# Scores by contractions of 64 rows, two heads at once, with the rotation's sums on GpSimd, in a fused cross-attention and feed-forward kernel

### What does this kernel compute?

```python
def _apply_rope(x, positions, max_wavelength=10000.0):
    ...
    x1, x2 = jnp.split(x, 2, axis=-1)
    return jnp.concatenate([x1 * cos - x2 * sin, x2 * cos + x1 * sin], axis=-1)

def _L0_xattn_ref(x, mem_seq, mem_mask, rms_scale, q_w, kv_w, out_w):
    ...
    q = jnp.einsum('BTD,NDH->BTNH', xn, q_w)
    kv = jnp.einsum('BSD,cKDH->cBSKH', mn, kv_w)
    k, v = (kv[0], kv[1])
    q = _apply_rope(q, q_pos) * HEAD_DIM ** (-0.5)
    k = _apply_rope(k, k_pos)
    q = q.reshape(B, T, NUM_KV, G, HEAD_DIM)
    logits = jnp.einsum('BTKGH,BSKH->BKGTS', q, k, preferred_element_type=jnp.float32)
    masked = jnp.where(mem_mask[:, None, None, None, :], logits, MASK_FILL)
    probs = jax.nn.softmax(masked, axis=-1).astype(x.dtype)
    enc = jnp.einsum('BKGTS,BSKH->BTKGH', probs, v).reshape(B, T, NUM_HEADS, HEAD_DIM)
    return jnp.einsum('BTNH,NHD->BTD', enc, out_w)

x = x + jnp.tanh(g_xattn[0]) * _L0_xattn_ref(_layernorm(x), ctx_1024, mask_BxS2_bk0, ...)
x = x + jnp.tanh(g_ffn[0]) * _L0_ffn_ref(_layernorm(x), w_gate, w_up, w_down)
```

### What does the change do?

- The query weights are laid out so that one query product gives the first 64 dimensions of two heads (even slots) and the next the second 64 dimensions of the same two heads (odd slots). VectorE still multiplies each by cosine and sine, into TQ.
- A new GpSimd function, `rotate`, subtracts and adds these products once for each pair of heads, which gives the rotated queries RQ: head 2k in partitions 0 to 63, head 2k+1 in partitions 64 to 127.
- The scores are then products of 64 rows, two heads in turn, each into its own bank; two tiles share a pair of banks and a call. The keys lie twice, once in each half of the partitions, and the mask goes in as 64 rows of 1/64 of the fill in either half.
- One row maximum covers both tiles and both banks.
- ScalarE does the exponentials first in a slot, before it normalises a row; the high part of the probabilities comes right after that. The maxima of a pair stand at the end of the slot that computes the scores. GpSimd normalises first, then rotates.
- The banks are dealt out anew: scores in 2, 3 and 4, 5; outputs in 7 and 6.

```diff
@@ -67,7 +67,8 @@
     es = ExitStack()
     with es:
         arena = es.enter_context(nc.sbuf_tensor("arena", [P, 207 * KB // 4], F32))
-        banks = [es.enter_context(nc.psum_tensor(f"bank{i}", [P, 512], F32)) for i in range(8)]
+        all_banks = es.enter_context(nc.psum_tensor("banks", [P, 8 * 512], F32))
+        banks = [all_banks[:, i * 512:(i + 1) * 512] for i in range(8)]
 
         def sem(name):
             return es.enter_context(nc.semaphore(name))
@@ -149,8 +150,8 @@
         RK = view(STATS + 6976, [2, HD // 2], F32)
         ONES = view(STATS + 7488, [P], BF16)
 
-        QCS = view(72 * KB, [2, 2, NH, CHUNK], F32)
-        QC, QS = QCS[:, 0], QCS[:, 1]
+        RQ = view(72 * KB, [2, NH // 2, 2, CHUNK], F32)
+        TQ = view(88 * KB, [2, 4, CHUNK], F32)
         XN = view(104 * KB, [2, D], F32)
         XN0 = view(112 * KB, [2, D], F32)
         XR = [view(at_kb * KB, [2, D], F16) for at_kb in (108, 110, 152, 154)]
@@ -190,7 +191,7 @@
         MU8 = view(a0, [BATCH, CTX], U8)
         RMS = view(a0 + 256, [KD], F32)
         ca = view(a0 + 288, [BATCH], F32)
-        NMX = view(a0 + 352, [2, NH], F32)
+        NMX = view(STATS + 7808, [2, 2, 4], F32)
         RSUM = view(a0 + 384, [2, NH], F32)
         RINV = view(a0 + 416, [2, NH], F32)
         v_pow, v_scale, v_undo = (view(a0 + 464 + 4 * i, [1], F32) for i in range(3))
@@ -228,9 +229,16 @@
             return v[:, bass.ds(n, 1)]
 
 
+        by_bank = all_banks[:, :].rearrange("p (b a c) -> p b a c", b=8, a=4)
+
+        def pair_of_banks(i):
+
+            first, second = pair_banks(i)
+            return by_bank[:, first:second + 1:second - first]
+
         bank4 = [b[:, :].rearrange("p (a c) -> p a c", a=4) for b in banks]
 
-        QB, LB, OB, SPARE = (0, 1), (2, 3, 4), (5, 6), 7
+        QB, OB, SPARE = (0, 1), (7, 6), 5
         MM = 6
         TURN_B = (4, 5, 6, 7)
 
...
@@ -467,7 +476,7 @@
                 HH = HD // 2
                 kcos, ksin = (RK[:, i].unsqueeze(1).broadcast_to([P, BATCH, HH]) for i in range(2))
                 k1, k2 = KVN[:, :, 0, 0:HH], KVN[:, :, 0, HH:]
-                r1, r2 = KR[:, :, 0:HH], KR[:, :, HH:]
+                r1, r2 = KR[:, :, 0:HH], KR2[:, :, 0:HH]
                 dve.wait_ge(ld_small, 16 * N_SMALL)
                 dve.wait_ge(asteps, AS["knv1"])
                 posted(nc.vector.tensor_tensor(r1, k1, kcos, ALU.mult))
@@ -478,8 +487,8 @@
                 posted(nc.vector.tensor_tensor(r1, r1, KM[:, 0], ALU.subtract))
                 posted(nc.vector.tensor_tensor(r2, r2, KM[:, 1], ALU.add))
                 dve.wait_ge(steps, n_steps[0])
-                posted(nc.vector.tensor_copy(KR2[:, :, 0:HH], r2))
-                posted(nc.vector.tensor_scalar(KR2[:, :, HH:], r1, -1.0, None, ALU.mult))
+                posted(nc.vector.tensor_copy(KR[:, :, HH:], r1))
+                posted(nc.vector.tensor_copy(KR2[:, :, HH:], r2))
                 marks["kr"] = n_steps[0]
 
             def out_edge():
@@ -511,11 +520,11 @@
                                                       VWP[:, b, 0, n, :], ALU.mult, ALU.subtract))
                 marks[f"vwl{b}{n}"] = n_steps[0]
 
-            def row_max(m):
-
-                dve.wait_ge(scores_ready, at(m))
-                dve.wait_ge(exp_ready, at(m - 2))
-                nc.vector.tensor_reduce(NMX[:, m % 2, :], bank4[score_bank(m)], axis=AX.X, op=ALU.max,
+            def row_max(i):
+
+                dve.wait_ge(scores_ready, at(2 * i + 1))
+                dve.wait_ge(exp_ready, at(2 * i - 3))
+                nc.vector.tensor_reduce(NMX[:, i % 2], pair_of_banks(i), axis=AX.X, op=ALU.max,
                                         negate=True).then_inc(max_ready, 1)
 
             def row_inverse(m):
@@ -533,8 +542,9 @@
                 dve.wait_ge(q_ready, at(h))
                 if n == 0:
                     dve.wait_ge(ld_tab[par], (c // 2 + 1) * 16)
-                    dve.wait_ge(scores_ready, at(c * TPC - TPC - 1))
-                nc.vector.scalar_tensor_tensor(QCS[:, :, par, n, :], banks[QB[h % 2]][:, :].unsqueeze(1).broadcast_to([P, 2, CHUNK]),
+                dve.wait_ge(rot_ready, at(h // 2 - 2))
+                both = TQ[:, h // 2 % 2, 1:3, :] if n % 2 else TQ[:, h // 2 % 2, 0:4:3, :]
+                nc.vector.scalar_tensor_tensor(both, banks[QB[h % 2]][:, :].unsqueeze(1).broadcast_to([P, 2, CHUNK]),
                                                q_undo, TAB[:, par], ALU.mult, ALU.mult).then_inc(roped, 1)
 
             def residual(m):
@@ -599,7 +609,6 @@
             values_low(0, 0)
             values_low(0, 1)
             row_inverse(0)
-            row_max(1)
             x_rows(2 * TPC, 3 * TPC)
             rope(4)
             row_inverse(1)
@@ -611,11 +620,10 @@
             rope(6)
             x_stats(3 * TPC + 2)
             x_stats(3 * TPC + 3)
+            row_max(1)
             x_rows(3 * TPC, 4 * TPC)
 
             for m in range(TILES):
-                for t in softmax_at(m):
-                    row_max(t)
                 if m > 1:
                     furthest(m - 2)
                 if m > 0:
@@ -623,7 +631,12 @@
                 if m + HEAD_AHEAD < TILES:
                     rope(m + HEAD_AHEAD)
                 for t in softmax_at(m):
+                    if t % 2 == 0 and t // 2 in pairs_at(m):
+                        row_max(t // 2)
                     row_inverse(t)
+                for i in pairs_at(m):
+                    if 2 * i not in softmax_at(m):
+                        row_max(i)
                 if m < NH:
                     values_low(1, m)
                 if m + 4 * TPC < TILES:
...
@@ -999,13 +1012,18 @@
                 step(nc.scalar.activation(VWP[:, b, 0, n, :], banks[VWB[b][n]][:, :], ACT.Copy, scale=v_scale),
                      f"vwh{b}{n}")
 
+            def col4(v, n):
+
+                return v[:, n:n + 1]
+
             def exps(m):
 
-                act.wait_ge(max_ready, at(m))
+                act.wait_ge(max_ready, at(m // 2))
                 act.wait_ge(prl_ready, at(m - 2))
                 for n in range(NH):
-                    last = nc.scalar.activation(EX[:, m % 2, n, :], bank4[score_bank(m)][:, n, :], ACT.Exp,
-                                                bias=NMX[:, m % 2, n:n + 1], accum_out=RSUM[:, m % 2, n:n + 1])
+                    scored = bank4[pair_banks(m // 2)[n % 2]][:, m % 2 * 2 + n // 2, :]
+                    last = nc.scalar.activation(EX[:, m % 2, n, :], scored, ACT.Exp,
+                                                bias=col4(NMX[:, m // 2 % 2, n % 2], m % 2 * 2 + n // 2), accum_out=RSUM[:, m % 2, n:n + 1])
                 last.then_inc(exp_ready, 1)
 
             def probs_high(m):
@@ -1068,14 +1086,16 @@
             probs_high(1)
 
             for m in range(TILES):
+                for t in softmax_at(m):
+                    exps(t)
+                if TILES - 1 in softmax_at(m):
+                    nc.scalar.activation(ca, ident[:, 0:BATCH], ACT.Sqrt)
                 if m + ROW_AHEAD < TILES:
                     if m % TPC == 0:
                         act.wait_ge(steps, marks[f"row{m + ROW_AHEAD}"])
                     norm_row(m + ROW_AHEAD)
                 for t in softmax_at(m):
-                    exps(t)
-                if TILES - 1 in softmax_at(m):
-                    nc.scalar.activation(ca, ident[:, 0:BATCH], ACT.Sqrt)
+                    probs_high(t)
                 if m < NH:
                     values_high(1, m)
                 if m > 0:
@@ -1084,8 +1104,6 @@
                     act.wait_ge(ld_peak, (m - M_FIRST + 1) * 16)
                     nc.scalar.activation(M_RAW, M_RAW, ACT.Abs,
                                          accum_out=M_SUM[:, m - M_FIRST:m - M_FIRST + 1]).then_inc(w_summed, 1)
-                for t in softmax_at(m):
-                    probs_high(t)
                 if gate_turn(m, 3):
                     gate_high(*gate_turn(m, 3))
             deviations(TILES - 1)
@@ -1238,21 +1256,25 @@
                         i += 1
                 last.then_inc(q_ready, 1)
 
-            def scores(m):
-
-                c, par, tt, b = place(m)
-                pe.wait_ge(roped, at(c * NH + NH - 1))
-                if bank_before(m) is not None:
-                    pe.wait_ge(exp_ready, at(bank_before(m)))
-                bank = score_bank(m)
-                nc.tensor.matmul(bank4[bank], ONES, MBR[:, b].unsqueeze(1).broadcast_to([P, NH, CTX]),
-                                 start=True, stop=False)
-                for n in range(NH):
-                    nc.tensor.matmul(bank4[bank][:, n, :], QC[:, par, n, tt * P:(tt + 1) * P], KT[:, b, 0, :],
-                                     start=False, stop=False)
-                    last = nc.tensor.matmul(bank4[bank][:, n, :], QS[:, par, n, tt * P:(tt + 1) * P], KT[:, b, 1, :],
-                                            start=False, stop=n == NH - 1)
-                last.then_inc(scores_ready, 1)
```

(109 more changed lines are left out.)

### Where does the old version spend its time?

One profiled execution on the slowest core, in us unless ns is written; L12 is line 12 of the kernel. 1 busy time (PEld: TensorE's weight loads), 2 busy tenths in 40 slices (PEclk: granted clock), 3 DMA queues, 4 the chain that ended last, 5 costly groups with the idle time before them and its releaser, 6 DMA issues.

```text
span 1126.6 us, 15707 instructions
## 1 busy us (share of the span) xinstructions
PE 1014.0 (90%) x4979; PEld 500.4 (44%) x4979; DVE 867.3 (77%) x1413; ACT 602.9 (54%) x993; POOL 140.5 (12%) x132
## 2 busy tenths in 40 slices
PE   3999899998999999999999999997002999999998
PEld 2555566564744444444444444443000444444443
DVE  6997887745778899877688899999899944455551
ACT  4667776655323233233899996766899222121220
POOL 1356566562000000000000000000000000000000
PEclk9999999999999999999999999999556999999999
DMA  9966977657476556678988862243995555444440
GB/s 281 316 121 152 219 186 161 154 138 174 152 206 195 155 171 189 192 251 238 258 292 305 293 228 112 104 156 124 248 370 190 187 187 187 156 167 158 144 157 37
DMA packets 197602, 217.26 MB, mean 193 GB/s; under 512 B 141234, under 2 KB 150706, under 8 KB 195378
## 3 DMA queue, kind: packets, MB, share of 16 engines
q1 hardware_dynamic: 196736, 216.57, 63.6%
q10 hardware_dynamic: 818, 0.13, 0.1%
HBM read 106.56 MB, written 76.55 MB: 163 GB/s over the span
## 4 chain that ended last, share of the span: by engine, by line
PE 82%; issue 9%; DVE 4%; DMA 2%; ACT 2%; POOL 1%; SPq 0%; ACTq 0%; POOLq 0%; DVEq 0%
PE bank L1318 42%; PE bank L1392 19%; PE bank L1236 6%; PE bank L1265 5%; PE bank L1411 3%; PE bank L1253 2%; PE bank L1251 2%; PE bank L1333 1%; DMA arena<-arena 1%; POOL arena L1448 1%; ACT arena L1007 1%; DMA arena<-in_L_xattn_rms_scale 1%; PE bank L1206 0%; PE bank L1248 0%; PE bank L1221 0%
## 5 line engine op out<-in xcount | busy, mean ns | idle before, releaser
L1318 PE MATMUL bank<-arena 128*128 (+1 forms) x2232 | 481.9, 379 | 0.0
L1318 PEld LDWEIGHTS bank<-arena 128*128 128x128 f16 x2232 | 218.4, 98 | 263.1
L1392 PE MATMUL bank<-arena 128*128 128x512 f16 x1008 | 217.7, 379 | 0.0
L1117 ACT ACTIVATE arena<-bank,arena 128x512 f32<-128x512 f32 x180 | 125.1, 706 | 149.1 <-PE bank L1318 110.2
L1392 PEld LDWEIGHTS bank<-arena 128*128 128x128 f16 x1008 | 98.6, 98 | 118.9
L1182 ACT ACTIVATE arena<-arena 128x1024 int16<-128x1024 f32 x42 | 48.3, 1151 | 161.6 <-DMA arena<-up_scratch 134.6
L902 DVE SCALAR_TENSOR_TENSOR arena<-arena 128x1024 int16<-128x1024 int16 x47 | 60.1, 1280 | 74.9 <-ACT arena L1182 74.6
L1236 PE MATMUL bank<-arena 128*128 128x512 f16 x384 | 89.3, 384 | 3.9 <-DVE arena L537 2.8
L1201 PE MATMUL bank<-arena 128*128 128x512 f16 (+1 forms) x67 | 17.5, 416 | 82.6 <-DVE arena L866 82.6
L1265 PE MATMUL bank<-arena 128*128 128x512 f16 x384 | 89.3, 384 | 2.5 <-DMA arena<-arena 2.5
L1432 POOL PARTITION_ALL_REDUCE arena<-arena x6 | 3.6, 596 | 602.5 <-DVE arena L748 258.3
(11 more groups left out here) (206 smaller groups left out, 1289.4 us busy)
## 6 DMA issues: line engine op xcount, KB each, us to landing
arena<-up_scratch SPq DMA_DIRECT2D x84, 512.0 KB, 5.0
gate_scratch<-arena SPq DMA_DIRECT2D x48, 512.0 KB, 3.8
arena<-gate_scratch SPq DMA_DIRECT2D x48, 512.0 KB, 5.0
up_scratch<-arena SPq DMA_DIRECT2D x48, 512.0 KB, 3.7
h_scratch<-arena SPq DMA_DIRECT2D x8, 1024.0 KB, 5.1
arena<-h_scratch SPq DMA_DIRECT2D x8, 1024.0 KB, 4.9
arena<-in_x SPq DMA_DIRECT2D x7, 1024.0 KB, 10.6
out<-arena SPq DMA_DIRECT2D x7, 1024.0 KB, 4.4
```

Source lines behind the costliest of these rows:

```text
L1117: nc.scalar.activation(STG[:, k % 3, o % 2, :], banks[o % MM][:, :], ACT.Copy, scale=(u_undo if up else g_undo)[:, o:o + 1]).then_inc(stg_ ...
L1318: last = nc.tensor.matmul(banks[o % MM][:, :], W[:, W_AT[o], a, k, :], XT[:, cx, x_part, k, :], start=i == 0, stop=i == 3 * KD - 1)
L1392: last = nc.tensor.matmul(banks[par * TPC + tt][:, :], part[:, par, o, tt * P:(tt + 1) * P], WD[:, o // KD, :, a, o % KD, :], start=i == 0 ...
```

### How long did it take before?

| | |
|---|---|
| time, median of 3 runs | 1127.28 us (1124.57 to 1127.86) |
| the profiled execution | 1128.42 us, span 1126.6 us |
| busy over the span | TensorE 90%, VectorE 77%, ScalarE 54%, GpSimd 12% |
| mean granted TensorE clock | 0.959 of full speed |
| attention stage | ends about 273 us after the start |
| granted clock in the stage | 1.00, but for 0.91 in 120 to 140 and in 260 to 280 us |

### Did it help?

Run time went up by 2.0%.

| | before | after |
|---|---|---|
| time, median | 1127.33 us | 1147.28 us (1145.39 to 1150.73) |
| ratio, 95% interval | | 1.0201 (1.0177 to 1.0226) |
| span of the profiled execution | 1126.6 us | 1146.2 us |
| mean granted clock | 0.959 | 0.948 |
| TensorE busy | 1014.0 us | 1001.2 us |

The kernel became 2.0% slower, with less work on TensorE. All of it lies in the attention stage: the first full product of the feed-forward part (L1318 before, L1339 after) begins at 299.6 us before and at 320.7 us after, 21.0 us later.

What follows compares the result with a forecast made beforehand. TensorE was taken to bound the attention stage: 1.0 us a tile over some 24 tiles, at most 24 us, cut by the other engines to 0.55 us a slot, 13 us, giving 1114 us, 8 times in 10 between 1103 and 1129 us.

Steps and rivals of the forecast that it cites:

- 13 us of gain: Attention stage: slots of about 6.6 us, a saving of 0.55 us in each of 24 slots.
- Scores side by side: Attention scores on TensorE: two 64-row halves run together, about 2.0 us a pair instead of 4.0; ceiling 24 us.
- The other engines take part of it back: Attention slots: VectorE some 6.0 us a tile, GpSimd about 70 us of 100; slots about 6.6 us against TensorE's 6.2.
- The path from the rope to the scores: Attention stage: GpSimd's rotation comes between the rope and the scores; no size given.
- The slower clock: Attention stage: 2.83 us idle between 120 and 140 us came with clock 0.91; twice that idle time makes 1133 us.
- other side: Attention scores: halves run one after the other, saving nothing, and rotation waits leave gaps; 1133 us, chance of slower 0.15.
- should hide the latency: Attention slots: earlier maxima and exponentials should hide the latency of pairing tiles; no size given.

### Why was the prediction wrong?

The prediction was 1114 us, in a range of 1103 to 1129 us; the kernel took 1147.28 us, 2.0% more than before. The main cause is the rotation that the change gives to GpSimd. With 12 of the 16 pairs of sums left out, and the scores reading old queries, the kernel took 1125.89 us, the kernel before being at 1124.26 us on the same chip. So the rotation costs 1.84%, 21 us, of the loss of 2.01%. That is not yet the whole miss, as 13 us of gain were forecast: another 6 us are the new order on ScalarE, and some 9 us were missing even in the best run (1119.98 us, 0.39% or 4 us less than before).

**Scores side by side: right.** The prediction let a pair of tiles take 2.0 us instead of 4.0, and counted 24 us at most, in 24 of the 32 tiles. A pair takes 2.11 us in the trace after where the clock is full, so TensorE has 30 us less work over all 16 pairs. The Trainium skill, TensorEngine Tiling (Array Packing), section Key Properties, says that different tiles of the array can load weights and multiply in parallel; the 2.11 us agree, the tiles here being its two halves of 64 rows. Five pairs that followed an idle gap took 2.8 to 4.0 us, so the scores came to 40.1 us in all instead of 64.0.

**"The other engines take part of it back": the step that failed.** It weighed the other engines by their mean busy time and charged 0.45 us a tile for them, 11 us in all. VectorE was put at 6.0 us a tile against TensorE's 6.2. GpSimd was put at about 70 us of 100, nearly 80 at the faster pace; two operations of 1.1 us for each pair of tiles in fact add 15 us to its 59.44, which makes 75, or 81 at the pace forecast. It came to 73.31 us at a slower pace, with sums of 1.48 and 1.31 us instead of 1.1 each. But the size was not the main fault: a mean below 100 did not mean that it cost nothing. Two things were taken too lightly:

- *The path from the rope to the scores.* The prediction named its place and gave it no price. In the trace after, one case runs from the rope's end at 230.69 us through inverse, normalisation (2.46 us) and two sums (1.57 and 1.26 us) to the scores at 236.34 us, 5.65 us, and TensorE idled 3.44 us of them. Seven such waits add to 16.6 us. When the sums were still done but no scores waited for them, the kernel took 1140.98 us: 0.55%, 6 us, came back.
- *The sums' time on GpSimd as such.* It costs 1.29%, 14 to 15 us: that is the distance from that run to the one with most sums left out. TensorE's waits for transposed rows and probabilities were 25.3 us with the sums and 13.4 us without. ScalarE's waits for the normalisation were 63.8 and 47.6 us in the same two runs. Done as the last thing in the slot, the unread sums left the kernel at 1142.11 us, no difference that can be told. With the sums read, rotating before normalising made it 1152.96 us, slower than the changed kernel.

**GpSimd's work also lengthens VectorE's.** The prediction kept VectorE's work at about 6.0 us a tile. For the same list of instructions VectorE was busy 864.5 us with most sums left out, 875.3 and 878.0 us with the sums done and unread. (It does not go by the sums alone: with the rotation ahead of the normalisation it was 870.2 us.) In the changed kernel the 128x4 scaling ahead of the inverse takes 303 ns on average, at a median of 162 and a longest of 1012 ns; before the change all 32 lay between 154 and 172 ns. The Trainium skill, SBUF — State Buffer, section "Who interferes with whom", says that a VectorE instruction in a two-port mode and one of GpSimd shut each other out for the whole instruction, and that scaling by a scalar can run in such a mode; operations of 0.17 us that take 1.08 us beside GpSimd, and end with its operation to within 0.03 us, agree with it. How the 14 to 15 us divide between this and GpSimd's own lateness for the next normalisation was not settled: no run here separates them.

**The slower clock, which the prediction priced only for its other side.** Up to the first full product of the feed-forward part, TensorE was idle for 24.4 us before and 57.1 us after, 32.7 us more; its busy time fell only from 275.3 to 263.6 us, 11.7 us. The difference is the 21.0 us by which that product comes later. That 30 us less work show as 11.7 us goes with the clock: the mean over the span fell from 0.959 to 0.948, so 46.2 us of full speed were missing before and 59.6 us after, an estimated 13 us more. It shows in the scores, 24 us less instead of 30, and in the query and output products, 186.7 us instead of 178.6 for the same number.

**Earlier exponentials and maxima "should hide the latency": not borne out.** The order that came with them costs time; whether they hide part of the latency was not tried by themselves. The new order on the kernel before, without half-height scores and rotation, took 1127.70 us, 0.34% (0.17 to 0.51%) more than before. ScalarE's high part stands there, and after the change, ahead of the deviations and waits for GpSimd's normalisation: 68.8 us of waits after the change, 15.1 us before. VectorE then waits for the deviations, 30.8 us. With most rotations left out, putting the high part back took the kernel from a ratio of 1.0017 to 0.9961, 6 us. With the rotation there it made no difference that can be told (1146.15 us), as TensorE then waited longer for the rotation instead, 24.4 us.

**The other side was forecast, for the wrong reason.** The prediction's slow case, 1133 us at a chance of 0.15, had the halves running in turn, which would save nothing. They ran side by side, and the loss came from the waits that it had put second. For these it had allowed twice an idle time of 2.83 us; the trace has nineteen gaps between 20 us and the feed-forward part, 39.8 us in all.

**Where the 30 us went.** With most rotations left out and the old place of the high part, the kernel was at 0.9961 of before, 4 us faster. From there the order costs 0.56%, the sums' time 1.29% and the scores' wait for them 0.55%, together the 2.0%. Of the 30 us some 25 did not come even in that best run. In its trace TensorE was busy 23.3 us less than before up to the feed-forward part, and idle 18.4 us more. 3.8 us of that idle time lie ahead of the first product, behind a first transfer of 9.8 us in that execution, where it took 5.7 us in the other one with most sums left out. Most of the rest are waits during the stage, the largest the outputs' wait for the transposed probabilities, 11.9 us in seven waits. What would shorten them was not tried, so the cause of this part stays open.

### What carries over to other kernels?

Work taken off the engine that sets the pace is worth only what the next round trip allows: follow one result from the engine that makes it, through every in-order list, back to the busy engine, add the durations, and compare the sum with the work that this engine has left in that time. Here that was 5.65 us against the 2.2 us that TensorE had left of its block of products, where a busy share of 73% suggested room. Before giving elementwise work to GpSimd, compare median and longest duration of VectorE's small operations: where 0.17 us becomes 1.08 us in places, as it did here before the change too, operations of the two engines already hold each other up. Here more work on GpSimd then lengthened VectorE's.

### What did the runs show of the hardware?

- At full clock, two float32 products of 64 rows in different halves of the array cost about as much as one of 128 rows: 2.11 us for a pair of tiles, eight products in each half and the mask in both, against 2.00 us for eight products of 128 rows and the mask.
- VectorE's scaling of 128x4 elements, 0.17 us at the median, took up to 1.08 us while GpSimd worked on two arrays, and ended when GpSimd's operation did, to within 0.03 us; GpSimd's normalisation, 1.08 us on average, took 2.46 us beside a VectorE product of 128x1536 elements.
- After an idle gap of 2.40 us TensorE's next twelve products took 4.44 us instead of 2.75, at a granted clock of 0.91 from 160 to 180 us; before the change the twelve behind a gap of 2.83 us took 4.42 us, at 0.91 from 120 to 140 us.
